# Twelve x buffers in the opening, expert casts at other places in attention, row one-hots in four pieces, six buffers for expert output

## What was changed

Four things are changed:

1. The opening's ring of x tiles has twelve buffers, not eight. VectorE takes the statistics of the third and fourth block before the transposed copies and the scans that stood ahead of them, and ScalarE normalizes those blocks ahead of the decays and states of earlier ones.
2. GpSimd issues four casts of expert weights in attention, at the 8th and 16th output product and the 21st and 28th gate product, where it issued five, at output products 1, 4, 7, 10 and 13. The fifth goes with those behind the loads of the shared weights.
3. The one-hots of rows (R1) are written in four pieces, one behind each of the first four shared products, not in one piece ahead of them all. The blocks' one-hots (B1) are scaled on ScalarE in 16 activations, not on GpSimd in one operation. The 64 products that use both stand before shared product 7, not 6.
4. The expert stage has six buffers for rows to be stored (YB), not four, and six for gathered rows (XR), not seven. The last stage has ten buffers for gathered expert rows (YG), not twelve, and three for x (XT), not four.

```diff
-        XS = [at(f"XS{i}", O_WD + (48 + 4 * i if i < 4 else 4 * i) * KB, [128, D], F32) for i in range(8)]
+        XS = [at(f"XS{i}", O_WD + (48 + 4 * i if i < 4 else 4 * i % 32) * KB, [128, D], F32) for i in range(12)]
...
-        NXR = 7
+        NXR = 6
...
-        YB = [at(f"YB{i}", OB + (18 + 2 * i) * KB, [128, 512], F32) for i in range(4)]
+        NYB = 6
+        YB = [at(f"YB{i}", OB + (18 + 2 * i if i < 4 else 24 + 2 * i) * KB, [128, 512], F32) for i in range(NYB)]
...
-        NYG = 12
+        NYG = 10
...
-        NXT = 4
+        NXT = 3
...
@@ sync_program
-                if i >= 8:
-                    sync.wait_ge(*xn_ready.val(i - 8))
-                sync.dma_start(out=XS[i % 8][:, :], in_=x[i * 128:(i + 1) * 128, :]
-                               ).then_inc(*xs_in[i % 8].inc(i, 16))
+                if i >= 12:
+                    sync.wait_ge(*xn_ready.val(i - 12))
+                sync.dma_start(out=XS[i % 12][:, :], in_=x[i * 128:(i + 1) * 128, :]
+                               ).then_inc(*xs_in[i % 12].inc(i, 16))
...
@@ gpsimd_program
             pool.wait_ge(*w_in["wot"].val(0))
+            pool.wait_ge(*xn_ready.val(11))
             load_wd(pool, 0, 8)
             pool.wait_ge(*xn_ready.val(NT - 1))
             load_wd(pool, 8, 16)
             parts = iter(range(3 * E1))
-            for n in (0, 3, 6):
-                pool.wait_ge(*o_full.val(n))
-                cast_expert(pool, next(parts))
+
+            pool.wait_ge(*o_full.val(7))
+            cast_expert(pool, next(parts))
+            pool.wait_ge(*g_full.val(20))
+            cast_expert(pool, next(parts))
...
-            for n in (9, 12):
-                pool.wait_ge(*o_full.val(n))
-                cast_expert(pool, next(parts))
+            pool.wait_ge(*o_full.val(15))
+            cast_expert(pool, next(parts))
+            pool.wait_ge(*g_full.val(27))
+            cast_expert(pool, next(parts))
...
-            pool.wait_ge(*g1_v.val("b1"))
-            pool.tensor_tensor(B1[:, :, :, :], B1[:, :, :, :],
-                               GC[:, 32:48].unsqueeze(1).unsqueeze(3).broadcast_to([128, 4, NT, NB]), OP.mult
-                               ).then_inc(*b1_ready.inc(0))
...
@@ scalar_program
             ln0(0)
             ln0(1)
+            ln0(2)
             bd(0)
-            ln0(2)
+            ln0(3)
             states(0)
             bd(1)
-            ln0(3)
             states(1)
...
+                    if n == 0:
+                        act.wait_ge(*g1_v.val("b1"))
+                    if n < 4:
+                        for i in range(4 * n, 4 * n + 4):
+                            act.activation(B1[:, :, i, :], B1[:, :, i, :], AF.Identity, scale=GC[:, 32 + i:33 + i]
+                                           ).then_inc(*b1_ready.inc(i))
...
@@ shared (TensorE)
-                if n == 5:
+                if n == 6:
                     token_of_rows(pe)
...
@@ vector_program
             minus_mean(1)
+            stats(2)
             keep_transposed(1)
-            for tb in range(2):
-                step_sizes(tb)
-                for i in range(4 * tb + 8, 4 * tb + 12):
-                    stats_of_tile(i)
-                aggregate(tb + 2)
-                state_scan(tb)
-                minus_mean(tb + 2)
-                keep_transposed(tb + 2)
-            for tb in range(2, 4):
-                step_sizes(tb)
+            minus_mean(2)
+            step_sizes(0)
+            stats(3)
+            keep_transposed(2)
+            state_scan(0)
+            step_sizes(1)
+            minus_mean(3)
+            keep_transposed(3)
+            for tb in range(1, 4):
+                if tb > 1:
+                    step_sizes(tb)
                 state_scan(tb)
...
-                        if n >= 4:
-                            vec.wait_ge(*y_out[n % 4].val(n - 4))
+                        if n >= NYB:
+                            vec.wait_ge(*y_out[n % NYB].val(n - NYB))
...
@@ places (VectorE, ahead of the shared products)
-            vec.tensor_tensor(R1[:, :, :, :], IOT[:, :].unsqueeze(1).unsqueeze(1).broadcast_to([128, 4, NT, 128]),
-                              RR[:, :, :].unsqueeze(3).broadcast_to([128, 4, NT, 128]), OP.is_equal
-                              ).then_inc(*g1_v.inc("r1"))
+
+        def rows_one_hot(vec, k):
+            vec.tensor_tensor(R1[:, k, :, :], IOT[:, :].unsqueeze(1).broadcast_to([128, NT, 128]),
+                              RR[:, k, :].unsqueeze(2).broadcast_to([128, NT, 128]), OP.is_equal
+                              ).then_inc(*g1_v.inc(("r1", k)))
...
@@ shared_vector
-                if n == 3:
+                if n < 4:
+                    rows_one_hot(vec, n)
+                if n == 4:
+                    token_weights(vec)
+                if n == 5:
                     block_weights(vec)
```

More of the change, by code:

```diff
@@ L313, in _program @@
         wd_in = sem("in_wd")
-        xs_in = [sem(f"x_tile_in{i}") for i in range(8)]
+        xs_in = [sem(f"x_tile_in{i}") for i in range(12)]
         x_stats = sem("x_stats")
@@ L376, in _program @@
         g1_s = sem("gating1_step_by_scalar")
-        gcon_in = sem("routing_constants_in")
         rank_full = sem("ranks_in_psum")
@@ L399, in _program @@
         ey_ready = sem("expert_out_kept")
-        y_out = [sem(f"expert_out_stored{i}") for i in range(4)]
+        y_out = [sem(f"expert_out_stored{i}") for i in range(NYB)]
         xt_in = [sem(f"x1_tile_in{i}") for i in range(NXT)]
@@ L420, in sync_program @@
                     sync.wait_ge(*w_in["wun"].val(0))
-                if i >= 8:
-                    sync.wait_ge(*xn_ready.val(i - 8))
-                sync.dma_start(out=XS[i % 8][:, :], in_=x[i * 128:(i + 1) * 128, :]
-                               ).then_inc(*xs_in[i % 8].inc(i, 16))
+                if i >= 12:
+                    sync.wait_ge(*xn_ready.val(i - 12))
+                sync.dma_start(out=XS[i % 12][:, :], in_=x[i * 128:(i + 1) * 128, :]
+                               ).then_inc(*xs_in[i % 12].inc(i, 16))
             for i in range(4):
-                sync.wait_ge(*xn_ready.val(8 + i))
+                sync.wait_ge(*xn_ready.val(12 + i))
                 sync.dma_start(out=XS[i][:, :], in_=x[i * 128:(i + 1) * 128, :]
@@ L473, in sync_program @@
             sync.wait_ge(*dn_full.val(31))
-            sync.dma_start(out=GC[:, :], in_=W["gcon"]).then_inc(*gcon_in.inc(0, 16))
             for i in range(2):
@@ L482, in sync_program @@
                     sync.wait_ge(*ey_ready.val(n))
-                    sync.dma_start(out=ysd[b * 128:(b + 1) * 128, dh * 512:(dh + 1) * 512], in_=YB[n % 4][:, :]
-                                   ).then_inc(*y_out[n % 4].inc(n, 16))
+                    sync.dma_start(out=ysd[b * 128:(b + 1) * 128, dh * 512:(dh + 1) * 512], in_=YB[n % NYB][:, :]
+                                   ).then_inc(*y_out[n % NYB].inc(n, 16))
                 if p == NP - 4:
@@ L560, in gpsimd_program @@
             for i in range(8, 12):
-                pool.wait_ge(*xs_in[i % 8].val(i))
+                pool.wait_ge(*xs_in[i].val(i))
             load_w(pool, "wga", WGA, 8192, 2048)
@@ L565, in gpsimd_program @@
             for i in range(12, NT):
-                pool.wait_ge(*xs_in[i % 8].val(i))
+                pool.wait_ge(*xs_in[i % 12].val(i))
             load_w(pool, "wot", WOT, 8192, 2048)
@@ L625, in gpsimd_program @@
             pool.dma_start(out=ONE[:, :], in_=W["ones"]).then_inc(*w_in["routing"].inc(0, 16))
+            pool.dma_start(out=GC[:, :], in_=W["gcon"]).then_inc(*w_in["routing"].inc(0, 16))
             pool.dma_start(out=IOT[:, :], in_=W["gcon"][:, 64:192]).then_inc(*w_in["routing"].inc(0, 16))
@@ L676, in gpsimd_program @@
                     load_w2(pool, p - 1 + NS)
-            for n in range(2 * NP - 4, 2 * NP):
-                pool.wait_ge(*y_out[n % 4].val(n))
+            for n in range(2 * NP - NYB, 2 * NP):
+                pool.wait_ge(*y_out[n % NYB].val(n))
             pool.wait_ge(*ey_full.val(2 * NP - 1))
@@ L710, in ln0 @@
                         act.wait_ge(*xt_full.val(i - 2))
-                    act.activation(XNB0[i % 2][:, :], XS[i % 8][:, :], AF.Identity,
+                    act.activation(XNB0[i % 2][:, :], XS[i % 12][:, :], AF.Identity,
                                    bias=NM0[:, i:i + 1], scale=RS0[:, i:i + 1]
@@ L1174, in token_of_rows @@
         def token_of_rows(pe):
-            pe.wait_ge(*g1_v.val("r1"))
-            pe.wait_ge(*b1_ready.val(0))
+            pe.wait_ge(*g1_v.val(("r1", 3)))
+            pe.wait_ge(*b1_ready.val(NT - 1))
             for k in range(4):
@@ L1285, in stats_of_tile @@
             def stats_of_tile(i):
-                vec.wait_ge(*xs_in[i % 8].val(i))
-                vec.bn_stats(ST0[:, i, 0:6], XS[i % 8][:, 0:512]).then_inc(*x_stats.inc((i, 0)))
-                vec.bn_stats(ST0[:, i, 6:12], XS[i % 8][:, 512:1024]).then_inc(*x_stats.inc((i, 1)))
```

(37 more changed lines are left out.)

## The program it belongs to

```python
x = L0_attn_x                                   # (8, 2048, 1024) float32
xn = _layernorm(x, axis=-1)
# layer 0: a gated state-space mixer, and a dense FFN with 8 low-rank experts, top 2
x = x + _L0_attn_ref(xn, ...) + _L0_ffn_ref(xn, ...)
# layer 1: a linear recurrence over the tokens, and 16 experts, top 4 of 2 groups, with a shared expert
xn = _layernorm(x, axis=-1)
x = x + _L1_attn_ref(xn, ...) + _L1_ffn_ref(xn, ...)

def _L0_attn_ref(x, W_in, W_state, W_dt, b_dt, A_log, W_C, D, W_out):
    u, gate = split(x @ W_in.T, 2)
    decay = exp(-minimum(softplus(u @ W_dt.T + b_dt), 10) * rate)
    h = d_t * h + (1 - d_t) * b_t               # scan over the tokens, b = u @ W_state.T
    return ((hs @ W_C.T) * silu(gate) + x * D) @ W_out.T

def _L1_ffn_ref(x, gate_w, w1, w2, w3, ws1, ws2, ws3):
    weights, indices = _gate(x, gate_w)         # softmax, best 2 of 4 groups, best 4 of 16 experts
    c = zeros((T, 16)).at[arange(T)[:, None], indices].add(weights)
    a = silu(einsum('td,edi->tei', x, w1)) * einsum('td,edi->tei', x, w3)
    y = einsum('tei,eid,te->td', a, w2, c)
    z = silu(x @ ws1) * (x @ ws3) @ ws2
    return y + z
```

## Where the time went without the edit

| | |
|---|---|
| time, median of 3 runs | 1986.74 us |
| the profiled execution's own time | 1991.62 us |
| its span, slowest core (all: 1950.4 to 1990.0) | 1990.0 us |
| PE (TensorE matmul) busy | 1804.2 us, 91% |
| DVE (VectorE) busy | 940.8 us, 47% |
| ACT (ScalarE) busy | 452.5 us, 23% |
| POOL (GpSimd) busy | 412.2 us, 21% |
| chain that ended last: PE, DMA, DVE, issue | 69%, 18%, 7%, 3% |
| moved by the core's DMA engines | 346.48 MB, 174 GB/s |

### Profiler output for the unedited kernel

How to read it: one execution, slowest core, us unless ns; L and a number is a source line. 1 busy time by engine, 2 the same in 40 slices (tenths; PEclk the granted TensorE clock), 3 DMA queues, 4 the chain that set the end, 5 groups by cost and what they waited for, 6 DMA issues and landing times.

```text
span 1990.0 us, 28654 instructions; the slowest of 8 cores (1950.4 to 1990.0 us)
## 1 busy us (share of the span) xinstructions
PE 1804.2 (91%) x9404; PEld 848.6 (43%) x9404; DVE 940.8 (47%) x1446; ACT 452.5 (23%) x721; POOL 412.2 (21%) x474
## 2 busy tenths in 40 slices
PE   3596999999999989999999997999899999998874
PEld 2342444444434434444434443445455455553331
DVE  3663555555552135555552178513233333332877
ACT  1521112222212122222212142123233233331000
POOL 0100001100000000000000011314454445442542
PEclk9798999999999999999999998999999999999997
DMA  7979566699966558999946599427877869577997
GB/s 182 202 126 156 178 147 124 106 130 129 130 128 132 135 120 128 131 131 130 129 88 146 132 143 110 164 103 226 290 213 240 263 199 253 181 275 235 330 324 278
DMA packets 103566, 346.48 MB, mean 174 GB/s; under 512 B 28352, under 2 KB 28608, under 8 KB 92928
## 3 DMA queue, kind: packets, MB, share of 16 engines
q0 software_dynamic: 60944, 233.28, 61.1%
q1 hardware_dynamic: 42480, 111.37, 16.2%
HBM read 577.48 MB, written 127.40 MB: 354 GB/s over the span
## 4 chain that ended last, share of the span: by engine, by line
PE 69%; DMA 18%; DVE 7%; issue 3%; ACT 2%; DVEq 0%; SPq 0%; ACTq 0%; POOLq 0%
PE PS L1020 18%; PE PS L1217 12%; PE PS L1096 10%; PE PS L1253 6%; DMA STR<-st 4%; DMA YG<-ysd,POS 4%; DMA XS<-x 3%; DMA ysd<-YB 3%; PE PS L1198 3%; PE PS L1192 3%; PE PS L1036 2%; PE PS L1022 2%; PE PS L1029 2%; DVE XT L1738 2%; PE PS L912 2%
## 5 line engine op out<-in xcount | busy, mean ns | idle before, releaser
L1020 PE MATMUL PS<-XNT,STR 128*128 128x512 bf16 x2048 | 485.7, 380 | 8.8 <-DMA STR<-st 5.5
L1217 PE MATMUL PS<-EW,XRT 128*128 128x512 bf16 x1264 | 300.6, 381 | 1.7 <-ACT XRT L813 1.3
L1020 PEld LDWEIGHTS PS<-XNT,STR 128*128 128x128 bf16 x2048 | 197.3, 98 | 240.4 <-issue 18.0
L1474 DVE TENSOR_TENSOR AR<-PS,SR 128x512 bf16<-128x512 f32 x256 | 176.2, 688 | 250.7 <-ACT SR L840 239.6
L840 ACT ACTIVATE SR<-PS 128x512 bf16<-128x512 f32 x256 | 139.5, 594 | 503.3 <-PE PS L1022 495.4
L1096 PE MATMUL PS<-WD,ACTT 128*128 128x512 bf16 x1024 | 229.0, 382 | 0.0
L1217 PEld LDWEIGHTS PS<-EW,XRT 128*128 128x128 bf16 x1264 | 120.9, 98 | 134.2 <-issue 5.8
L1578 DVE TENSOR_TENSOR EA<-PS,ES 128x512 bf16<-128x512 f32 x79 | 54.6, 692 | 244.5 <-PE PS L1217 244.5
L1253 PE MATMUL PS<-EW,EAT 128*128 128x512 bf16 x632 | 151.5, 382 | 12.4 <-DVE YB L1586 11.3
L599 POOL DMA_DIRECT2D STR<-st x61 | 32.5, 533 | 573.0 <-PE PS L1036 573.0
L1096 PEld LDWEIGHTS PS<-WD,ACTT 128*128 128x128 bf16 x1024 | 99.9, 98 | 120.2 <-issue 4.6
(11 more groups left out here) (213 smaller groups left out, 1956.7 us busy)
## 6 DMA issues: line engine op xcount, KB each, us to landing
ysd<-YB SPq DMA_DIRECT2D x158, 256.0 KB
STR<-st POOLq DMA_DIRECT2D x64, 608.0 KB, 9.6
w13c<-w POOLq DMA_DIRECT2D x32, 1024.0 KB, 17.8
XS<-x SPq DMA_DIRECT2D x32, 512.0 KB, 10.8
w2c<-w POOLq DMA_DIRECT2D x16, 1024.0 KB, 16.4
WD<-wd POOLq DMA_DIRECT2D x16, 512.0 KB, 10.3
x1p<-XS SPq DMA_DIRECT2D x16, 512.0 KB, 5.2
XST<-x1p SPq DMA_DIRECT2D x16, 512.0 KB, 3.7
```

What stands on the lines that cost most here:

```text
L1020: pe.matmul(bank[:, :], lhsT=w[:, k * 1024 + dc * 128:k * 1024 + (dc + 1) * 128], rhs=XNT[:, dc, tok], start=dc == 0, stop=False)
L1217: m = pe.matmul(PS[bank][:, :], lhsT=XRT[p % 2][:, dc, :], rhs=w[:, lo + dc * 512:lo + (dc + 1) * 512], start=dc == 0, stop=dc == 7)
L1474: vec.tensor_tensor(AR[n % 4][:, :], PS[2 + i % 2][:, :], SR[n % 3][:, :], OP.mult).then_inc(*a_ready.inc(n))
```

## Forecast, written ahead of the run

The prediction took TensorE to bound most of the kernel, with each part aimed at its idle time; -8 - 15 - 8 - 6 + 3 = -34 us gave 1953 us, range 1935 to 1974.

## Measured

The edit saved 0.94% of the run time.

The changed kernel takes 0.9906 of the time of the one before, with a 95% interval of 0.9883 to 0.9929: a gain of 0.94%, or about 19 us of 1986.74. Executions in which a die ran at a lower clock, which makes either kernel some per cent longer, are left out of every ratio. The profiled executions took 1991.62 us before and 1968.64 us after: this pair lies 23 us apart, a little more than the kernels do.

The account below looks back on a forecast made before the run.

Parts of the forecast that it names:

- -8 for the opening: Opening: twelve buffers ask for the last x tiles earlier, taking 8 us off 14.6 us of TensorE waiting for normalized tiles.
- -15 for attention: Attention output product: casts moved behind the block take 15 us off a 20.9 us wait; one cast still meets reloads.
- -8 for the shared products: Shared products: one-hots in pieces, an estimated 11 us in all, take 8 us off a 12.0 us wait for VectorE.
- -6 for the experts: Expert stage: six YB buffers take 6 us off the output products' 11.3 us wait for copies, which wait for stores.
- +3 for the last stage: Last stage: bytes set the pace at a DMA share of 0.93; fewer buffers cost an estimated 3 us.
- The rival that the opening's earlier loads had emptied the DMA engines: Attention, from a follow-up: twelve x buffers end opening loads earlier; casts put back, stage stays about 126 us; no chance given.
- only just: Shared products: one-hot pieces of 2.8 us beside a product of 0.69 us barely keep up with TensorE.
- The way it could end slower: Last stage waits for each reload, 2 us for each of 16 tiles, 32 us; about 2009 us; slower by over 2%: 0.03.

## Looking back

### Why the prediction was wrong

I had forecast 1953 us, 34 us less, as -8 for the opening, -15 for attention, -8 for the shared products, -6 for the experts and +3 for the last stage. The measured gain is about 19 us, 0.94%.

**The main cause of the gain** are two of the four parts. The first is attention's casts, of which fewer meet the stores and reloads of x tiles: with only the casts put back, the kernel took 0.9989 (0.9967 to 1.0011) of the time of before, against 0.9906 (0.9883 to 0.9929) with them moved, which is some 16 us (an estimate from the two ratios), and the attention stage took 136.1 us against 125.7. The second is the one-hots ahead of the shared products: the stage fell from 128.9 to 114.7 us on the median core. Two steps of the forecast failed: the opening gave 1.5 us and not 8, and the experts gave 2.9 us on the median core and lost 3.7 us on core 5, the slowest, where I had taken off 6.

The stages of the profiled pair do not add up to the whole without a rest. They make 23 us on core 5, and the executions together 19. And with the casts put back the shared stage was still 14.2 us shorter than before on the median core, while the kernel was at most 0.3% shorter; where the rest of it went is not known.

**Attention, forecast -15: right in mechanism and nearly in size.** The stage lost 12.9 us, and PE's wait for x tiles fell from 20.9 to 9.0 us. Casts still meet the ring, as I had said of one: a store of an x tile took 20.4 us, from 152.2 us on, with one cast issued at 147.0 and one at 156.7 us. The rival that the opening's earlier loads had emptied the DMA engines falls: with the old opening and the new casts the stage took 126.7 us.

**The shared products, forecast -8: right place, mis-sized; it gave -14.2.** I had taken the one-hots of the rows at 11 us, from 0.69 us for 512 columns, and had no term for what GpSimd does beside them. Before, they took 17.2 us, 8.76 of them beside GpSimd's multiplication of the blocks' one-hots, during which VectorE's operation stood still: 17.2 - 8.76 leaves 8.5 us, and in one piece with the multiplication moved to ScalarE it measured 8.7 us. The wait of 12.0 us also left PE at half clock behind it (granted 0.50): eight products took 3.57 us there in place of 1.89. All of that is gone. Moving the multiplication alone gained 10.5 us and cutting the one-hots into pieces alone 11.9, so either takes most of the 14.2. That pieces keep up "only just" was a fair reading, but it cost nothing: a piece and VectorE's product take 2.9 us of the 3.46 us that PE needs for the next sixteen of its own products, and PE waits nowhere among them.

**The opening, forecast -8: the step that failed first.** I had taken x tiles as the limit, and asking for them earlier as worth 8 us of PE's 14.6 us of waiting for normalized tiles. The chain of waits of before does show an x load of 22.0 us. That is how long the transfer took, not how long anything waited for it. From the kernel before, core 5: the piece of the chain (start us, us), VectorE's first statistics of that tile in the timeline, and its waits for x tiles (us in total, times, longest us):

```profile
52.32 21.97 DMA XS<-x
...
74.38 0.69 DVE L1287 BATCH_NORM_STATS2 ST<-XS 128x6 f32<-128x512 f32 x1 [1.23 <-DMA XS<-x]
...
DVE ST L1287 <- DMA XS<-x: 16.7, 5, 4.4
```

VectorE waited 16.7 us for x tiles over the whole opening, of which 1.23 us fell to that one; the rest are the start and the first tiles. What the traces show in its place is the round of each block through the work of three engines, VectorE, ScalarE and PE: from the third block to the fourth it took 14.9 us with all tiles at hand, and before 16.3 us, with the 1.23 us of waiting in it. The new order does take the last statistics early (they end at 61 us, before at 75.6), but decays and scans then pile up behind the fourth normalization, three rounds of 5.1 us between ScalarE and VectorE where two stood before, and the first gate activation comes at 93.8 us in place of 97.6. PE waits longer for it, 5.3 us against 3.5, and its next eight products run at half clock (granted 0.50, before 0.71), 3.57 us in place of 2.48. To the first attention output product 1.5 us are left in the profiled pair. Over all the runs it came at 125.7 to 127.8 us with the changed opening (five executions), at 128.4 and 129.3 us with the old one, and at 127.2 us with twelve buffers in the old order. The opening as a whole is worth some 1 to 3 us, and what the buffers and the order are worth singly is not told apart.

**The experts, forecast -6: the step that cost most, since it fell on the core that ends last.** I took the copies' wait of 11.3 us for a lack of buffers. It stands where the DMA engines are full: before, two of the three waits, 2.4 and 4.5 us long, lie in a stretch from 1412 to 1434 us with a DMA share of 0.99. In the changed kernel core 5 has a share of 1.00 and 1.01 over 40 us at two places where slots change to new experts, and a load of expert weights takes 25 us there. These are the two places on the chain of waits of the changed kernel, core 5:

```profile
1379.17 25.07 DMA EW<-w13c,WIX
1404.59 3.37 PE PS L1222 x8
...
1512.96 25.08 DMA EW<-w13c,WIX
1538.39 3.57 PE PS L1222 x8
```

PE now waits for the weights themselves, 15.5 us, and its next products ran at a granted clock of 0.50 behind the second of these waits, 3.57 us for eight. With four output buffers and seven for rows put back, core 5 waited 8.8 us for copies and 5.8 us for weights, and its stage took 489.7 us against 490.5. The kernel's time was not distinguishable (0.9890, 0.9863 to 0.9916), and that is what shows that the buffers gave nothing at the end. On the median core, which has little of this wait, six buffers are worth 4.6 us, but the time is that of the slowest core.

**The last stage, forecast +3: right in the profiled pair, +3.9, for a reason beside the one I gave.** In six executions with three x buffers it took 172.4 to 175.0 us, so 3.9 to 6.5 us more than the 168.5 of before. Not the bytes alone: with three x buffers VectorE waits for x tiles, 17.9 us on core 5, where before it had waited for gathered rows:

```profile
DVE XT L1738 <- DMA YG<-ysd,POS: 11.9, 14, 1.2
```

With four x buffers the stage was 2.3 us shorter than in the changed kernel.

**The way it could end slower** that I named, a wait for each reload in the last stage that costs 32 us, did not come as a time; its mechanism did, at an eighth to a fifth of the size.

**What stays open.** Why the weights of core 5 land late, and when. With the one-hots in one piece, the same expert program took core 5 469.2 us, with one wait of 3.1 us for weights. With four x buffers core 3 was slow instead, at 483.0 us, and not by weights: PE waited for none there, and PE's weight loads had 20.5 us of idle time in 48 short gaps that the profile puts down to nothing. The inputs are the same each time, so something from outside the core seems to take part. That cores meet at the HBM is only argued. Not told apart by any run are also the seventh row buffer, the ten in place of twelve buffers for gathered expert rows, and the place of the 64 products behind one more shared product.

### What to carry to other kernels

A DMA of 20 us on the chain of waits is a transfer that began early, not a wait of 20 us: before buying buffers for it, read how long its reader waited, and how far apart the blocks come when nothing is missing. When a buffer wait appears in stretches where the DMA engines are full, more buffers may only rename it, as here on core 5. Weigh every stage by the core that ends last, not by the median: in the profiled pair 28 us on the median core were 23 us at the end. And where two parts of a change remove the same stall, undo each alone and both orders count: here 10.5 and 11.9 us of a common 14.2.

### What the runs showed of the hardware

VectorE's comparison of two SBUF inputs stood still while GpSimd's multiplication ran, which also reads SBUF: 8192 columns took 17.2 us in place of 8.7, and a piece of 2048 columns 8.90 us in place of 2.28, ending 2.14 us after GpSimd did. A VectorE product with one of its inputs in PSUM was not slowed, 0.69 us beside the same GpSimd operation. The Trainium skill, SBUF — State Buffer, section "Who interferes with whom", states that a VectorE instruction with two SBUF inputs contends with a GpSimd instruction that reads SBUF, that the shared port pair is "an exclusive lock", and that "Issue order, not op shape, decides who blocks". Both traces agree: GpSimd's operation began 0.09 and 2.00 us ahead, kept its 8.76 us, and VectorE's stood for what was left of them. That VectorE would hold up GpSimd when it comes first, no run here shows. Moved to ScalarE, the same scaling in 16 activations slowed nothing: the pieces took 2.28 us, and 2.27 without it.

At a DMA share near 1 the bytes moved still differ: core 5 moved 314 GB/s at a share of 1.00 from 1370 to 1410 us in the changed kernel, and 350 GB/s at 0.98 in the same window of the kernel with the one-hots in one piece, whose experts had begun 8 us earlier. The share tells that the engines are occupied, not how many bytes they move; what made the difference is not shown.
